# Both halves of a transposed score tile through one add, one exponential and one SBUF scratch

**Profiler page.** One profiled execution on the slowest core, in us unless ns is written; L12 is line 12 of the kernel. 1 busy time (PEld: TensorE's weight loads), 2 busy tenths in 40 slices (PEclk: granted clock), 3 DMA queues, 4 the chain that ended last, 5 costly groups with the idle time before them and its releaser, 6 DMA issues.

```text
span 6272.9 us, 67014 instructions; the slowest of 8 cores (6198.5 to 6272.9 us)
## 1 busy us (share of the span) xinstructions
PE 4040.6 (64%) x19072; PEld 1840.5 (29%) x19072; DVE 2125.8 (34%) x3843; ACT 1032.5 (16%) x1966; POOL 445.2 (7%) x426
## 2 busy tenths in 40 slices
PE   3244464444444444444446649989999899898997
PEld 1021122222222222222222214434344344343443
DVE  3545434555555555555542231111111111111111
ACT  4200002333333333333330200000000000000000
POOL 0000000000000000000000001111111111111111
PEclk7577675555555555555557859999999999999999
DMA  4511110000000000000003026867768767676686
GB/s 169 167 24 20 30 27 17 1 1 1 1 1 1 1 1 1 1 1 1 1 18 74 16 22 67 77 65 71 72 63 80 68 64 75 62 74 66 64 81 98
DMA packets 705653, 273.49 MB, mean 44 GB/s; under 512 B 686847, under 2 KB 686976, under 8 KB 700684
## 3 DMA queue, kind: packets, MB, share of 16 engines
q0 software_dynamic: 689744, 194.05, 31.1%
q1 hardware_dynamic: 15548, 75.15, 3.5%
HBM read 452.69 MB, written 8.39 MB: 74 GB/s over the span
## 4 chain that ended last, share of the span: by engine, by line
PE 51%; DVE 15%; DMA 9%; DVEq 8%; ACT 8%; issue 8%; PEldq 1%; ACTq 1%; PEld 0%; SPq 0%; POOLq 0%
PE psum L1185 24%; DVEq L274 8%; PE psum L1217 7%; DMA arena<-Wd 6%; ACT psum L875 4%; PE psum L959 4%; PE psum L841 3%; DVE psum L934 3%; ACT arena L947 2%; PE psum L653 2%; PE psum L900 2%; PE psum L716 2%; DVE arena L865 2%; PE psum L1006 2%; DVE arena L621 2%
## 5 line engine op out<-in xcount | busy, mean ns | idle before, releaser
L1185 PE MATMUL psum<-arena 128*128 128x512 bf16 x7040 | 1523.3, 379 | 21.5 <-DMA arena<-Ws_gate 21.5
L1185 PEld LDWEIGHTS psum<-arena 128*128 128x128 bf16 x7040 | 689.4, 98 | 855.0 <-issue 26.0
L1217 PE MATMUL psum<-arena 128*128 128x512 bf16 x3520 | 818.3, 392 | 172.0 <-DMA arena<-Wd 119.1
L841 PE MATMUL psum<-arena 64*128 64x512 bf16 (+1 forms) x640 | 261.7, 563 | 544.3 <-ACT psum L875 533.9
L1195 DVE TENSOR_TENSOR arena<-arena,psum 128x1024 bf16<-128x1024 bf16 x110 | 134.3, 1221 | 1346.5 <-PE psum L1185 1346.5
L875 ACT ACTIVATE psum<-psum,arena 128x256 f32<-128x256 f32 (+7 forms) x256 | 305.9, 1195 | 1683.0 <-DVE arena L870 1683.0
L1217 PEld LDWEIGHTS psum<-arena 128*128 128x128 bf16 x3520 | 344.8, 100 | 645.5 <-issue 283.4
L947 ACT ACTIVATE arena<-psum 128x256 bf16<-128x256 f32 x1152 | 420.6, 382 | 558.2 <-DVE psum L934 346.5
L1191 ACT ACTIVATE arena<-psum 128x1024 bf16<-128x1024 f32 x110 | 112.5, 1023 | 2307.3 <-PE psum L1185 2307.3
L934 DVE TENSOR_TENSOR psum<-psum,arena 128x256 f32<-128x256 f32 x1152 | 441.7, 426 | 107.6 <-PE psum L925 99.8
L1223 DVE TENSOR_TENSOR arena<-psum,arena 128x1024 f32<-128x1024 f32 x160 | 195.9, 1224 | 787.9 <-PE psum L1217 783.1
(11 more groups left out here) (92 smaller groups left out, 2669.4 us busy)
## 6 DMA issues: line engine op xcount, KB each, us to landing
arena<-Wg POOLq DMA_DIRECT2D x88, 512.0 KB, 6.6
arena<-Wu POOLq DMA_DIRECT2D x88, 512.0 KB, 6.8
arena<-Wd POOLq DMA_DIRECT2D x128, 352.0 KB, 5.7
arena<-x_fm SPq DMA_DIRECT2D x32, 1024.0 KB, 5.0
arena<-x_own_fm SPq DMA_DIRECT2D x32, 512.0 KB, 3.7
arena<-Ws_gate POOLq DMA_DIRECT2D x22, 512.0 KB, 7.6
arena<-Ws_up POOLq DMA_DIRECT2D x22, 512.0 KB, 7.4
arena<-Ws_down POOLq DMA_DIRECT2D x32, 352.0 KB, 5.5
```

The costliest lines, as they stand in the source:

```text
L841: nc.tensor.matmul(PS(b, 0, nn), lq, kv[bs:bs + 64, h2 * T + c * 512: h2 * T + c * 512 + nn], start=True, stop=True),
L1185: nc.tensor.matmul(PS(b), w[:, f * 128:(f + 1) * 128], ln2v[:, f * NQ + c * 512: f * NQ + c * 512 + 512], start=fr, stop=la),
L1217: nc.tensor.matmul(PS(b), w[:, c * 128:(c + 1) * 128], hsb[:, c * NQ + c2 * 512: c * NQ + c2 * 512 + 512], start=fr, stop=la),
```

**Old kernel.**

- Time, median of 2 runs: 6477.61 us (6359.57 and 6595.66)
- Profiled execution, its own time: 6274.47 us
- Profiled execution, span of the slowest core: 6272.9 us
- Granted TensorE clock, mean of each core: 0.740 to 0.744
- PE / DVE / ACT busy in the span: 64% / 34% / 16%
- Stretch 2200 to 2500 us (attention): PE / DVE / ACT busy: 136.99 / 156.95 / 102.87 us of 300
- Granted clock in that stretch: 0.51

**Computes.**

```python
x = x + attention(layernorm(x))   # 32 query heads in 4 groups over 8 K/V heads, d = 64, causal
#   att = softmax(where(causal, q k^T / 8, -inf));  y = att v;  y @ Wo.T + bo
x = x + ffn(layernorm(x))         # shared SwiGLU + 8 experts, top 2
```

**Patch.** The two adds into PSUM and the two exponentials of a key tile become one add of 512 columns, which reads the two banks together and writes a new f32 scratch in SBUF, and one exponential that reads this scratch. The mask add of the last two key tiles works in the scratch. There is one such scratch for all key tiles.

```diff
+    o_stscr = A.alloc(512 * 4)
...
+    stscr = A.view(o_stscr, 0, 128, 512, F32)
...
-            for pi, pb in enumerate((pbA, pbB)):
-                sch.op("vector", lambda b=pb, p2=pi, bv=ncbv: nc.vector.tensor_tensor(
-                    out=PS(b, 0, 256), in0=PS(b, 0, 256),
-                    in1=bv[:, p2 * 256:(p2 + 1) * 256], op=OP.add),
-                    reads=(f"ps{pb}", f"ncbt_{par}"), writes=(f"ps{pb}",))
-                if kt >= nkt - 2:
-                    kt2 = kt - (nkt - 2)
-                    sch.op("vector", lambda b=pb, q2=qt, k2=kt2:
-                           nc.vector.tensor_tensor(
-                               out=PS(b, 0, 256), in0=PS(b, 0, 256),
-                               in1=maskT[:, q2 * 1024 + k2 * 512:
-                                         q2 * 1024 + k2 * 512 + 256],
-                               op=OP.add),
-                           reads=(f"ps{pb}", "c_maskT"), writes=(f"ps{pb}",))
-                sch.op("scalar", lambda b=pb, k=kt, p2=pi: nc.scalar.activation(
-                    out=PT[:, k * 512 + p2 * 256: k * 512 + (p2 + 1) * 256],
-                    in_=PS(b, 0, 256), func=AF.Exp),
-                    reads=(f"ps{pb}", "acttab"), writes=(f"PT{kt}",))
+            span = psum_h[:, pbA * 512: pbA * 512 + 1024].rearrange(
+                "p (b c) -> p b c", c=512)[:, :, 0:256]
+            ptoks2 = (f"ps{pbA}", f"ps{pbB}")
+            sch.op("vector", lambda sp=span, bv=ncbv: nc.vector.tensor_tensor(
+                out=stscr.rearrange("p (b c) -> p b c", c=256), in0=sp,
+                in1=bv.rearrange("p (b c) -> p b c", c=256), op=OP.add),
+                reads=ptoks2 + (f"ncbt_{par}",), writes=("stscr",))
+            if kt >= nkt - 2:
+                kt2 = kt - (nkt - 2)
+                sch.op("vector", lambda q2=qt, k2=kt2:
+                       nc.vector.tensor_tensor(
+                           out=stscr, in0=stscr,
+                           in1=maskT[:, q2 * 1024 + k2 * 512:
+                                     q2 * 1024 + (k2 + 1) * 512],
+                           op=OP.add),
+                       reads=("stscr", "c_maskT"), writes=("stscr",))
+            sch.op("scalar", lambda k=kt: nc.scalar.activation(
+                out=PT[:, k * 512:(k + 1) * 512], in_=stscr, func=AF.Exp),
+                reads=("stscr", "acttab"), writes=(f"PT{kt}",))
```

**Estimate beforehand.** One scratch makes VectorE's add and ScalarE's exponential alternate, 1.51 us per unmasked tile against 0.96. Losses of 246 and 61 us sum to +307, cut by a tenth to +280, giving 6700 us, range 6560 to 6860.

**Outcome.** The kernel now needs 5.3% more time.

The changed kernel takes 6658.46 us (median of 11 runs, 6614.65 to 6912.64) against 6352.89 us (median of 10 runs, 6269.13 to 6595.66). The ratio is 1.0528, with a 95% interval of 1.0459 to 1.0597: 5.3% slower. In some executions the cores of one die run at a lower granted clock than the others; the ratio leaves those out, the two medians do not.

What follows compares the result with a forecast made beforehand.

Steps and rivals of the forecast that it cites:

- the sign: Whole kernel: slower, since the add and exponential no longer overlap; chance of slower by over 2% 0.88.
- 512-column add: VectorE, attention: one wide add costs about what the 512-column copy does, 0.69 us, against two of 0.426.
- the exponential: ScalarE, attention: one of 512 columns takes about 0.60 to 0.66 us, against two of 0.382; 0.62 in the sum.
- the way from ScalarE back to VectorE: Handoff from exponential to next add: estimated equal to the way there, 0.10 us, within 1.51 us a tile.
- the 448 tiles without mask: Attention: each takes 1.51 us against 0.96, 0.55 us more; together they lose 246 us.
- the 128 with one: Attention, masked key tiles: four adds, 1.72 us, become a serial chain of 2.20 us; 0.48 us x 128 = 61 us.
- the ends of the iterations: Attention iterations: a tenth taken off the sum for their ends, from +307 to +280 us.
- the matmuls would no longer end the wait: Ahead of the add in attention: the wait ends with the exponential, no longer with the matmuls.
- freeing the banks earlier: PSUM banks in attention: their earlier release buys nothing, as matmuls no longer end the wait.
- The rival: Attention: wide instructions and handoffs total 1.0 us a key tile, time stays about 6470 us; chance of within 2% 0.10.
- the feed-forward part: Feed-forward part of the kernel: untouched by the change.
- the base: Time of the kernel before: uncertain, from 6274 us in the profiled execution to 6478 us in the median.

**Why the prediction was right, and which term was too small.**

**The main cause.** The change made all key tiles share one scratch, so the add of a tile had to wait for the exponential of the tile before, and the exponential for its own add. VectorE and ScalarE took turns where they had overlapped, and a key tile took 1.66 us in place of 0.96 us. It is shown from both sides. With a second scratch and all else of the change kept, the attention took 2213.6 us, against 2662.1 us with one and 2300.3 us before the change. With the old narrow instructions in PSUM and nothing but an ordering that makes the next tile's add wait for the exponentials, it took 2617.6 us: 317.3 of the 361.8 us lost, without scratch or wide instruction. The attention is compared on core 5; in each kernel its eight cores agree within 6 us.

**The forecast.** I forecast 6700 us (6560 to 6860) and slower by over 2% with chance 0.88. Measured were 6658.46 us and a ratio of 1.0528 (1.0459 to 1.0597). The reasoning that gave the sign held: fewer instructions and less busy time on both engines are worth nothing when the two must alternate. The adds' busy time fell from 552.5 to 487.1 us, and the idle time ahead of the adds of -max-log(sum) rose from 107.6 to 505.9 us.

**The instructions.** I took a 512-column add as 0.69 us from the 512-column copy, and it was 692 ns. I took the exponential as 0.62 us; it was 629 ns. The Trainium skill (Perfetto Trace Analysis, Optimizing Scalar/DVE Operations) says that ScalarE pays more overhead per instruction on SBUF than on PSUM; the traces agree, 629 ns out of the scratch against 597 ns for the same exponential out of the two banks.

**The mis-sized term: the way from ScalarE back to VectorE.** I estimated it at 0.10 us, equal to the way there. It was 0.24 us, and so a tile took 1.66 us and not 1.51. The reason is the order of the waits. Behind the wait for ScalarE, the last to be met, stood two waits for matmuls that were long done, and each was still gone through, at 0.07 us. With the ScalarE wait put last and nothing else changed, the way back was 0.10 us, a tile took 1.52 us, and the attention took 78.8 us less. With the order that the scheduler made, the attention was 361.8 us above the kernel before, with the other order 283.0. The Trainium skill (Perfetto Trace Analysis, Identifying Dependency Chains) notes that an instruction that waits on several engines may have separate wait instructions ahead of it; that they cost time one after the other is what these runs show.

**The terms of the sum.** I forecast 246 us for the 448 tiles without mask, 61 us for the 128 with one, and took 27 us off for the ends of the iterations, with no row for it. On core 5 the tiles without mask took 312.3 us more (434.8 to 747.1 us, from the first add of an iteration to the first add of its two masked tiles), and with the ScalarE wait put last 247.5 us more, which is my 246. The masked tiles took only 39.4 us more (259.1 to 298.5 us). I had compared four adds, 1.72 us, with a chain that ends with the exponential; but the last exponential lay on the path before the change too, and there I had left it out. This is the last pair of masked tiles of one iteration of the kernel before (core 4), its first add, last add and last exponential:

```profile
2206.07 0.43 DVE L934 TENSOR_TENSOR psum<-psum,arena 128x256 f32<-128x256 f32 x1 [0.42 <-PE psum L925]
...
2209.16 0.43 DVE L941 TENSOR_TENSOR psum<-psum,arena 128x256 f32<-128x256 f32 x1
2209.72 0.38 ACT L947 ACTIVATE arena<-psum 128x256 bf16<-128x256 f32 x1 [0.51 <-DVE psum L941]
```

The pair took 2210.10 - 2206.07 = 4.03 us and not 2 x 1.72 = 3.44, and 0.51 us of it come after the last add. Nothing came off for the ends: the rest of the attention grew by 361.8 - 312.3 - 39.4 = 10.1 us. So it is in part luck that my total of +280 us lies next to the 283.0 us of the kernel with the ScalarE wait last: the masked term was too large, and the 27 us taken off, which no run shows, made up for it.

**The price of the wide instructions.** I said that the matmuls would no longer end the wait and that freeing the banks earlier buys nothing; in the trace they are over 0.42 us before the add starts. That holds with one scratch only: with two, the matmuls waited for the wide add alone (228.2 us in all), and the attention took 2213.6 us; with the same wide instructions working in the PSUM banks they waited for the exponential (336.0 us), and it took 2306.5 us. The rival was that the halved counts cancel the lost overlap, with a key tile at 1.0 us. It fails on the handoffs: a tile took 1.66 us. With wide instructions that stay in the alternating bank pairs the kernel ran at 1.0026 (0.9947 to 1.0105) of the kernel before, so merging by itself was worth nothing here. A bank pair then goes round in 2.07 us for two tiles against 1.92 us; that the first half no longer starts while the second is in work is my reading of it, not tested. The Trainium skill (the same page, Optimizing Scalar/DVE Operations) says that grouping can improve throughput if the engine is saturated, and that breaking instructions up may help where it is not and causes bubbles elsewhere. The traces agree in part: over a stretch of the attention before, VectorE was busy 156.95 of 300 us, and merging in PSUM saved busy time but no time. In the loop itself it was busy 1.50 of 1.92 us, and there the merged instructions did gain once the scratch alternated, 0.83 us a tile against 0.96.

**The size of the whole.** On core 5 the span grew by 364.0 us and the attention by 361.8 us, so the feed-forward part had no share in it. I set the base at about 6420 us (6700 less 280), too high against the measured 6352.89 us, and the rise too low (280 against 361.8 us); the two errors partly cancel in 6700, so that it lies within 42 us of the measured median is in part luck.

What the runs leave open: with the other order of waits the tiles without mask took 64.8 us less (747.1 to 682.3) and the masked ones 9.2 us less (298.5 to 289.3), 74.0 of the 78.8 us. The other 4.8 us were not traced, nor were the 10.1 us outside the tiles above.

**What to carry to other kernels.**

When two engines pass a buffer back and forth, write the loop of that buffer as a sum (producer, handoff, consumer, handoff back) and divide it by the number of buffers: here 1.65 us / 1 with one scratch and 1.65 / 2 with two, and the engines' busy time told neither. The pace can't fall below the busy time of one engine for a tile, so the quotient is a pace only as long as it is the larger of the two. Before merging instructions or moving an intermediate, count the buffers that rotate at that point, before and after. Where one instruction waits for several engines, put the wait that is met last at the end.

**What the runs showed of the hardware that was not expected.**

- Waits that are already met cost about 0.07 us each when they stand behind the one that is met last: the add began 0.10, 0.17 and 0.24 us after the exponential's end with none, one and two of them behind. With the one for ScalarE put last, the attention took 78.8 us less than 2662.1.
- A VectorE add that reads 2 x 256 columns from two PSUM banks in one instruction costs the same as one of 512 columns anywhere else here: 692 ns into SBUF, 695 ns back into the two banks, 692 ns from SBUF to SBUF (the mask add), 691 ns for a copy out of one bank.
- Two narrow adds back to back took 0.76 us, not the 0.43 + 0.09 + 0.43 = 0.95 us that were expected: the profile has the second start about 0.33 us after the first. The two exponentials gave most of it back, since they ended 0.61 us after the adds and not 0.48. So the turn-taking with narrow instructions took 0.76 + 0.61 + 0.17 = 1.54 us a tile and not the 1.59 us that were expected.
